# Cross-attention and a block-quantized feed-forward layer: filling transposes between the first x transposes, and the beginning in another order

### What does this kernel compute?

```python
def _layernorm(x, axis=-1, eps=1e-05):
    m = jnp.mean(x, axis=axis, keepdims=True)
    v = jnp.var(x, axis=axis, keepdims=True)
    return (x - m) / jnp.sqrt(v + eps)
...
# x (4, 2048, 512), ctx (4, 77, 512), bias (4, 16, 2048, 77), 16 heads of 32
qp = (q @ wq_w.T).reshape(B, N, H, D) * scale
kp = (k @ wk_w.T).reshape(B, -1, H, D)
vp = (v @ wv_w.T).reshape(B, -1, H, D)
attn = jax.nn.softmax(jnp.einsum('bnhd,bmhd->bhnm', qp, kp) + attn_bias, axis=-1)
x = jnp.einsum('bhnm,bmhd->bnhd', attn, vp).reshape(B, N, C)
return x @ proj_w.T + proj_b
...
# lowprec_linear: x and w are rounded in blocks of 32 to a shared exponent and 3 mantissa bits
h = lowprec_linear(x, w_fc, b_fc, M_BITS_FC, BLOCK_K)        # 512 -> 2048
h = jax.nn.gelu(h, approximate=False)
return lowprec_linear(h, w_proj, b_proj, M_BITS_PROJ, BLOCK_K)  # 2048 -> 512
...
x = x + _L0_xattn_ref(_layernorm(x), ctx, ctx, bias, ...)
x = x + _L0_ffn_ref(_layernorm(x), ...)
```

### Which lines change?

TensorE's 48 opening transposes stay; 44 more of the same kind follow the transposes of x tiles 0 and 1, and 20 more those of tiles 2 and 3. VectorE norms tiles 0 and 1 before it takes the moments of tiles 2 and 3, and takes the moments of tiles 4 to 7 after the first two query groups. On GpSimd the two key memsets come before the first `rstd1` and two others between the two `rstd1`. ScalarE copies one column into a new small tile before anything else, and both halves of the query weights before the keys. The loads of the three biases come after those of the query weights, and the value weights before x tiles 4 to 7.

```diff
-        WARM_UP = 48
+        WARM_UP = (48, 44, 20)
...
             load_weight(ctx_sb[:], ctx_t, ctx_loaded)
-            load_b(b_fc, B_FC, F // D)
-            load_b(proj_b, B_PROJ, 1)
-            load_b(b_proj, B_OUT, 1)
             load_weight(wk_raw, wk, wk_loaded)
             for i in range(2):
                 part = slice(i * (D // 2), (i + 1) * (D // 2))
                 load_weight(wq_raw[:, :, part], wq[:, part], wq_loaded[i])
+            load_weight(wv_raw, wv, wv_loaded)
+            load_b(b_fc, B_FC, F // D)
+            load_b(proj_b, B_PROJ, 1)
+            load_b(b_proj, B_OUT, 1)
             for t in range(QT, TILES):
                 load_x(t)
-            load_weight(wv_raw, wv, wv_loaded)
...
-            rstd1(0)
-            rstd1(1)
             nc.gpsimd.memset(keys_hi[:].bitcast(F32), 0.0).then_inc(zeroed, 1)
             nc.gpsimd.memset(keys_lo[:].bitcast(F32), 0.0).then_inc(zeroed, 1)
+            rstd1(0)
             nc.gpsimd.memset(v_rows[:], 1.0).then_inc(zeroed, 1)
             nc.gpsimd.memset(vals, 0.0).then_inc(zeroed, 1)
+            rstd1(1)
...
+            act.wait_ge(zeroed, 1)
+            nc.scalar.copy(table_probe[:], eps[:, 0:1])
             for t in range(QT):
                 evacuate_xn(t)
             upper_wq(0)
+            upper_wq(1)
             act.wait_ge(k_done, 1)
...
-            upper_wq(1)
             evacuate_q(0, 0, 0)
...
             for pair in range(QT // 2):
                 moments1(pair)
-            for t in range(QT):
-                normalize1(t)
+                normalize1(2 * pair)
+                normalize1(2 * pair + 1)
             for t in range(QT):
                 lower_xn(t)
             lower_wq(0)
-            for pair in range(QT // 2, QT):
-                moments1(pair)
             lower_wq(1)
...
             lower_q(0, 0, 0)
             lower_q(0, 1, 1)
+            for pair in range(QT // 2, QT):
+                moments1(pair)
+            bias_added(0, 0)
+            maxima(0, 0)
             for t in range(QT, TILES):
                 normalize1(t)
-            bias_added(0, 0)
-            maxima(0, 0)
...
-            for i in range(WARM_UP):
-                nc.tensor.transpose(bank[V_BANK].bitcast(BF16)[:, 0:P], ident_bf[:], ident_bf[:])
-            for t in range(QT):
-                transpose_xn(t)
+            def keep_warm(n):
+                for i in range(n):
+                    nc.tensor.transpose(bank[V_BANK].bitcast(BF16)[:, 0:P], ident_bf[:], ident_bf[:])
+
+            keep_warm(WARM_UP[0])
+            for pair in range(QT // 2):
+                transpose_xn(2 * pair)
+                transpose_xn(2 * pair + 1)
+                keep_warm(WARM_UP[pair + 1])
```

More of the change, by code:

```diff
@@ L123, in xattn_ffn @@
         neg_one = sb("neg_one", [P, 1], F32)
+        table_probe = sb("table_probe", [P, 1], F32)
         hid = sb("hid", [P, 2, F], F32)
```

### What does the profiler show before the change?

How to read it: one execution, slowest core, us unless ns; L and a number is a source line. 1 busy time by engine, 2 the same in 40 slices (tenths; PEclk the granted TensorE clock), 3 DMA queues, 4 the chain that set the end, 5 groups by cost and what they waited for, 6 DMA issues and landing times.

```text
span 209.7 us, 3939 instructions; the slowest of 8 cores (206.9 to 209.7 us)
## 1 busy us (share of the span) xinstructions
PE 184.8 (88%) x1032; PEld 129.8 (62%) x1032; DVE 160.8 (77%) x273; ACT 97.6 (47%) x244; POOL 137.2 (65%) x148
## 2 busy tenths in 40 slices
PE   5379999986799997999999679992999999999993
PEld 5369857876787976988888446760343343444451
DVE  2598377798952999989999948698888888887841
ACT  0062523796643816668677458243235254152130
POOL 2397104699969249999999917437498687656330
PEclk9855599997999999999999969998599999999999
DMA  6899998149599975998983210022223242372721
GB/s 131 250 323 330 317 278 256 31 137 264 153 178 281 213 170 110 201 230 266 216 176 52 68 36 2 0 52 50 55 50 77 60 113 53 100 139 63 153 83 67
DMA packets 42375, 30.30 MB, mean 145 GB/s; under 512 B 33535, under 2 KB 34675, under 8 KB 42355
## 3 DMA queue, kind: packets, MB, share of 16 engines
q1 hardware_dynamic: 42163, 29.98, 58.9%
q0 software_dynamic: 192, 0.08, 0.2%
HBM read 19.91 MB, written 2.12 MB: 105 GB/s over the span
## 4 chain that ended last, share of the span: by engine, by line
PE 37%; DVE 22%; POOL 18%; issue 15%; DMA 3%; ACT 2%; DVEq 1%; SPq 1%; POOLq 0%; ACTq 0%
POOL hid L389 9%; PE psum L1017 7%; PE psum L992 5%; POOL hq L392 4%; PE psum L1033 3%; PE psum L904 3%; PE psum L907 3%; DVE psum L752 3%; PE psum L911 3%; DMA x_all<-x 3%; DVE hid L769 2%; POOL hq L467 2%; DVE ham L752 2%; PE psum L894 2%; PE psum L1041 2%
## 5 line engine op out<-in xcount | busy, mean ns | idle before, releaser
L467 POOL TENSOR_TENSOR hq<-hid,hmag 128x512 bf16<-128x512 f32 x24 | 24.6, 1047 | 20.7 <-DVE hid L769 20.7
L389 POOL TENSOR_TENSOR hid<-hid,hmag 128x1024 f32<-128x1024 f32 x16 | 30.6, 1915 | 10.2 <-DVE hmag L710 10.2
L500 ACT ACTIVATE prob<-prob,nmx 128x77 f32<-128x77 f32 x128 | 34.2, 350 | 2.1 <-DVE nmx L670 2.1
L530 ACT ACTIVATE psum<-psum 128x512 f32<-128x512 f32 x32 | 18.6, 584 | 32.0 <-PE psum L992 32.0
L992 PE MATMUL psum<-wfc_t,xn 128*128 128x512 bf16 x128 | 33.1, 405 | 0.0
L392 POOL TENSOR_TENSOR hq<-hid,hmag 128x1024 bf16<-128x1024 f32 x16 | 30.7, 1918 | 2.3
L1017 PE MATMUL psum<-wpj_t,prob 128*128 128x512 bf16 x128 | 29.1, 379 | 0.0
L947 PE MATMUL psum<-pairs 124*128 124x66 f32 (+1 forms) x160 | 20.7, 271 | 1.1 <-DVE xn_lo L638 0.8
L992 PEld LDWEIGHTS psum<-wfc_t,xn 128*128 128x128 bf16 x128 | 12.3, 103 | 15.2 <-issue 5.0
L1017 PEld LDWEIGHTS psum<-wpj_t,prob 128*128 128x128 bf16 x128 | 12.5, 98 | 14.8
L947 PEld LDWEIGHTS psum<-pairs 124*128 124x128 f32 x160 | 19.4, 191 | 2.2 <-issue 2.0
(11 more groups left out here) (113 smaller groups left out, 367.1 us busy)
## 6 DMA issues: line engine op xcount, KB each, us to landing
bias_in<-bias SPq DMA_DIRECT2D x8, 616.0 KB, 6.2
hid<-w_fc SPq DMA_DIRECT2D x8, 512.0 KB, 9.6
hid<-w_proj SPq DMA_DIRECT2D x8, 512.0 KB, 5.5
x_all<-x SPq DMA_DIRECT2D x8, 256.0 KB, 7.9
out<-x_all SPq DMA_DIRECT2D x8, 256.0 KB, 2.3
wfc_t<-wk SPq DMA_DIRECT2D x1, 1024.0 KB, 8.9
wpj_t<-wq SPq DMA_DIRECT2D x2, 512.0 KB, 10.6
wfc_t<-wv SPq DMA_DIRECT2D x1, 1024.0 KB, 12.0
```

What stands on the lines that cost most here:

```text
L389: nc.gpsimd.tensor_tensor(w, w, magic, ALU.add).then_inc(wchunk_sum, 1)
L467: nc.gpsimd.tensor_tensor(by_block(hq[:, t % 2, part], XB), by_block(hid_slot[t % 3][:, part], XB), spread(hmag[:, t % 2, k * XB:(k + 1) * ...
L500: last = nc.scalar.activation(part, part, ACT.Exp, bias=nmx[:, t % 2, h:h + 1])
L530: nc.scalar.activation(u_bank(t, k), u_bank(t, k), ACT.Gelu).then_inc(gelu_ready, 1)
```

### What were the times without the change?

| | us |
|---|---|
| median of 3 runs (lowest to highest) | 212.35 (211.83 to 212.69) |
| profiled execution | 211.22 |
| span of its slowest core | 209.7 |
| TensorE busy in it | 184.8 (88%) |
| VectorE busy | 160.8 (77%) |
| GpSimd busy | 137.2 (65%) |
| ScalarE busy | 97.6 (47%) |

### What was predicted before the run?

The prediction took TensorE at half clock to bound the kernel where the change acts. Savings of 3.4, 1.4 and about 1.3 us summed to 6.1 us; it kept 5 us after the give-back: 212.35 - 5 = 207.3 us, between 205.0 and 210.0.

### Did it help?

New time over old: 0.9945, so faster.

The changed kernel took 210.95 us in the median of 20 runs (209.71 to 221.79), the kernel before 212.24 us beside it: a ratio of 0.9945, with a 95% interval of 0.9920 to 0.9971. The change gains 0.55%, 1.2 us, where 5 us were forecast.

A forecast was written before the change was run, and what follows sets the result against it.

The forecast's parts named there:

- The half clock at the beginning goes, 3.4 us on the keys and 1.4 us on the queries: TensorE at full clock: key matmuls take about half of 6.95 us; nine query matmuls drop from 0.39 to 0.235 us each.
- The keys begin 1.3 us sooner, when their weights land: TensorE's key matmuls: weights land at 13.5 us against a start at 15.03 us, and issue earlier; about 1.3 us saved.
- All of it is on the path, and the softmax and the weight quantization behind it start from there: By the value product, the whole 6.1 us gain is on TensorE's path; softmax and weight quantization start from there.
- ScalarE's wait for the projection weights gives back up to 2 us: ScalarE's copy, due near 36 us before the first probability copies, waits up to 2 us for weights landing near 38 us.
- 5 us in all: Whole kernel: 5 us kept of the 6.1 us sum after the give-back, 212.35 - 5 = 207.3 us.

### Why was the prediction wrong?

**The main cause.** The changed kernel came to the first scores 4 us sooner and lost all but 0.8 us of it by 57 us, chiefly because TensorE's clock, now full at the beginning, fell to half in the first tile's attention. The profile shows 0.50 from 44 to 52 us on the slowest core, and a fall somewhere between 40 and 56 us on all eight, where five of eight had one before. With filling transposes that held the clock there, the kernel took 208.98 us, 2.9 us less than the kernel before beside it (211.85 us), where the changed kernel alone gained 1.2 us. From the first tile's second row maxima (those of its second half of the heads) to the queries of tiles 4 to 7 it was 15.2 us with the clock held and 16.9 us without, in the median of the cores, although the fillers made the first products later.

**What brought the fall on early** was ScalarE. It had reached its copy of the projection weights before they had landed, waited for 1.0 to 2.07 us, and TensorE of the slowest core, behind it, was busy for only 1.71 us of 40 to 44 us. With those weights loaded earlier that wait was gone, TensorE of core 0 was busy for 3.05 us of the stretch, and the clock between 44 and 48 us was 0.69 to 1.00 on the eight cores in place of 0.50 to 0.87; the queries of tiles 4 to 7 came 1.65 us sooner in the middle core. But TensorE idled elsewhere too, and six cores still fell: four before 48 us, which lost nothing by it that the spans show, and two from 52 us, which ended 3 us and more behind the others. Three runs took about 208.5 us, seven 210.6 to 212.1 us.

**A second loss comes with the new order.** Even with a full clock and without ScalarE's wait, it took 15.2 us from the second row maxima to the queries of tiles 4 to 7, where the cores of the kernel before that kept their clock took 13.7 us. VectorE's small operation on the block maxima of the feed-forward weights (`ham`) now meets GpSimd's long one that makes the lower part of the projection weights (`wp_lo`). In the profiles of the eight kernels the two met on 50 cores, and on each VectorE's operation ended 0.05 to 0.06 us behind GpSimd's; on the other 14 it took 0.20 us. Here are core 3 of the changed kernel with the projection weights earlier and, below it, core 4 of the kernel before, both at full clock:

```profile
44.86 4.55 POOL L449 TENSOR_TENSOR wp_lo<-wpj_t,wp_hi 128x2048 fp32r<-128x2048 f32 x1
...
47.71 1.75 DVE L709 TENSOR_SCALAR ham<-ham 128x64 int32<-128x64 int32 x1
...
45.81 4.54 POOL L448 TENSOR_TENSOR wp_lo<-wpj_t,wp_hi 128x2048 fp32r<-128x2048 f32 x1
...
50.12 0.28 DVE L706 TENSOR_SCALAR ham<-ham 128x64 int32<-128x64 int32 x1
```

These 1.47 us (1.75 - 0.28) are what the two times, 15.2 and 13.7 us, differ by. In the changed kernel itself the two losses do not add: on five of its eight cores VectorE, held up by TensorE, reached its operation only when GpSimd was done. GpSimd's operation ended 8.2 us behind the second row maxima in the kernel before, 9.6 us in the changed kernel and 9.7 us with the new order but no new fillers, so the order brings the meeting. That this comes of the moments of tiles 4 to 7, now taken in the middle of VectorE's work, is likely but not shown, and no run was made to keep the two operations apart.

Point by point:

- *The half clock at the beginning goes, 3.4 us on the keys and 1.4 us on the queries.* Right. On the slowest cores the keys took 3.75 us in place of 6.95 us; between the medians, the keys took 3.55 us in place of 6.66 us, and from the first queries to the value product it was 5.71 us in place of 7.40 us: 3.1 and 1.7 us. The 44 and 20 filling transposes at the beginning did this: without them, in the new order, the keys took 6.94 us on the slowest core and the kernel 215.65 us.
- *The keys begin 1.3 us sooner, when their weights land.* Wrong: 0.8 us later in the middle core. On the slowest core the weights had landed by 3.41 + 9.7 = 13.1 us, but TensorE began to transpose tiles 2 and 3 at 12.99 us and then had 20 fillers, 1.28 us of work in program order, ahead of the keys. In the kernel before, too, the keys had followed the transposes of tiles 2 and 3 and not the weights: on its slowest core the weights had landed by 4.64 + 8.9 = 13.5 us, the transposes ran from 13.30 us for 1.94 us, and the keys from 15.03 us. Tiles 2 and 3 were only 0.3 us sooner, since VectorE took their moments behind the norms of tiles 0 and 1, which took 1.97 us. This term was mis-sized by 2 us, and the fillers' own price was missing.
- *All of it is on the path, and the softmax and the weight quantization behind it start from there.* Right up to the first bias add (33.33 to 29.37 us). Wrong for the weight quantization: GpSimd's `wp_lo`, which follows its first part, ended only 2.0 us sooner in the middle core (51.19 to 49.16 us), and that is the second loss.
- *ScalarE's wait for the projection weights gives back up to 2 us.* The wait was there and of that size (1.0 to 2.07 us). The step that failed is the price put on it: it was counted as its own length, once. On the first products it cost little (they came 1.97 us after the second row maxima, 1.63 us before), but with the idle time that it brought TensorE lost its clock, and that cost 1.7 us. The sum had a term for the half clock at the beginning and put it at nothing in every other place.
- *5 us in all.* 1.2 us was measured. With the same 24, 10 and 24 filling transposes in the first tile's attention of both kernels the difference was 212.25 - 208.98 = 3.3 us. These fillers cost the kernel before 1.3 us (15.0 us from the second row maxima to the queries of tiles 4 to 7, in place of 13.7 us) and the changed kernel nothing (15.2 us with and without them), where VectorE was held up anyway. So my estimate, from these numbers, is that at full clock and without such fillers the change is worth about 2 us (3.3 - 1.3). No run shows it on all eight cores: with the projection weights earlier and fillers in the gaps only, two cores fell late and the kernel took 211.2 to 211.8 us.

The Trainium skill, "TensorE: Matmul & The Clock Gate", section "What's actually happening", says that the half clock is the default and that activity releases it. The traces agree: 1.00 on all eight cores with the fillers in the first tile's attention, and without them 0.50 on the slowest core from 44 us, behind a stretch in which TensorE was busy for 1.71 of 4.00 us.

The profile of the kernel before shows already what a faster beginning loses, on another core than the slowest. Its core 2 kept the clock for part of the keys and came to the value product 3 us ahead of core 4. Timeline and one stretch (busy us of PE, PEld, DVE, ACT and POOL, then PEclk, DMA share and GB/s) of core 2, and below them of core 4:

```profile
14.74 4.74 PE L1033 MATMUL psum<-ctx_sb,wfc_t 128*128 128x77 f32 x32
24.99 3.60 PE L1041 MATMUL psum<-wfc_t,ctx_sb 128*77 128x512 f32 x8
...
48.00:52.00 4.00, 4.00 (x21) 3.73 (x20) 3.38 (x6) 2.17 (x8) 3.16 (x2) 0.62 1.14 352
...
14.41 6.95 PE L1033 MATMUL psum<-ctx_sb,wfc_t 128*128 128x77 f32 x32
27.94 3.60 PE L1041 MATMUL psum<-wfc_t,ctx_sb 128*77 128x512 f32 x8
...
48.00:52.00 4.00, 2.96 (x24) 2.90 (x24) 3.62 (x7) 2.32 (x8) 3.50 (x2) 1.00 1.18 200
```

And their spans and mean clocks:

```profile
core 2: 206.9 us, clock 0.950
...
core 4: 207.1 us, clock 0.942
```

Core 2's lead of 2.95 us at the value product ended as 0.2 us, and between the two points stand a wait of ScalarE for the projection weights (1.00 us, none on core 4) and a clock of 0.62. That was the changed kernel in small.

### What carries over to other kernels?

Ask of an engine that is made faster not only what it will wait for, but whether the new waits cost it its clock: a wait of 2 us can cost more than itself on the engine behind it. Read the granted clock by stretch on all cores before summing a gain, since on eight cores the one that falls sets the time, and a core that already runs the way the change wants shows where the gain goes. Ask the same of every engine in the new order: a small operation that comes to run beside a long one of another engine can wait for its end (1.75 us in place of 0.28 us here). Filling work has a price wherever the engine's own work is ready: 20 fillers held the keys up by 1.1 us (15.10 - 13.99), and 24 in a gap of 0.8 us held the first products up by 1.2 us (2.86 us after the second row maxima in place of 1.63 us).

### What did the runs show that was not expected?

The cores of one run differ by 2 us and more, and where a core's clock falls is a large part of it: in the changed kernel with the projection weights earlier the two cores that fell late spanned 209.9 and 210.2 us, the other six 205.4 to 206.8 us. Which cores end last changes from run to run.

Two norms beside GpSimd's memsets took as long as four alone. In the changed kernel's timeline, VectorE:

```profile
6.90 1.97 DVE L634 TENSOR_SCALAR xn<-x_all,mv,rs 128x512 f32<-128x512 f32 x2 [1.30 <-POOL rs L375]
...
30.57 2.04 DVE L634 TENSOR_SCALAR xn<-x_all,mv,rs 128x512 f32<-128x512 f32 x4
```

In the kernel before, two such norms took 1.00 us ahead of the memsets and 3.06 us beside them (its slowest core). No run here took the memsets away, so that they are the reason is not shown.

In the run with the projection weights earlier and fillers in the gaps only, the granted clock stood at neither of its two usual levels for a while between 26 and 44 us, on all eight cores (between 30 and 36 us 0.81 on six of them, 0.94 and 0.95 on two). Core 3 of it, with TensorE busy throughout:

```profile
30.00:40.00 10.00, 10.00 (x56) 9.09 (x55) 9.28 (x16) 7.23 (x16) 6.89 (x9) 0.81 0.63 197
```

With the new order alone it was at 0.81 on cores 4 to 7 for a while between 32 and 40 us, and on none of cores 0 to 3.
